# Sorting 50,000 edges on one core: low-bit one-hots with columns innermost, in-column ranks by products, and a share of the scaling on VectorE

## The edit

The one-hots of the low bits get their 16 columns as the innermost dimension, and are compared with an iota that ScalarE has repeated 16 times beforehand. The rank in the column, until now 16 instructions of VectorE that compare, mask and sum a column each, becomes one comparison and one masking of the whole block, with 16 small products on TensorE that add the sums to the looked-up starts in PSUM. The destinations go to memory straight from their own layout instead of by a transpose. Of seven placed columns, two are scaled on VectorE in one comparison and one multiplication, and five by ScalarE. The next block's one-hots are made before the rows of the block are chosen. Cut to its core:

```diff
+BY_VECTOR, PARTS = 2, 6
...
+def by_vector_of(blk):
+
+    return BY_VECTOR if placed_of(blk) == PLACED else 0
...
-        self.lo_hot, self.lo_b = sb("lo_hot", [P, 2, BLK, P], BF16), sb("lo_b", [P, RC], BF16)
-        self.before, self.above = sb("before_p", [P, P], BF16), sb("above", [P, P])
+        self.lo_hot, self.lo_b = sb("lo_hot", [P, 2, P, BLK], BF16), sb("lo_b", [P, RC], BF16)
+        self.iota_x, self.ones_b = sb("iota_x", [P, P, BLK], BF16), sb("ones_b", [P, NT], BF16)
...
-        self.dst_dram = b.dram("dst_rows", [RC, P], U16)
+        self.dst_dram = b.dram("dst_rows", [N_BLK, P, BLK], U16)
...
 def lo_one_hots(e, b, r, blk):
 
     n, c0 = columns_of(blk), blk * BLK
-    return e.tensor_tensor(r.lo_hot[:, blk % 2, 0:n, :], b.iota_b[:, :].unsqueeze(1).to_broadcast([P, n, P]),
-                           r.lo_b[:, c0:c0 + n].unsqueeze(2).to_broadcast([P, n, P]), ALU.is_equal)
+    return e.tensor_tensor(r.lo_hot[:, blk % 2, :, 0:n], r.iota_x[:, :, 0:n],
+                           r.lo_b[:, c0:c0 + n].unsqueeze(1).to_broadcast([P, P, n]), ALU.is_equal)
...
-            e.wait_ge(rows_kept, 2)
+            e.wait_ge(starts, 1)
+            e.dma_start(r.dst_dram.rearrange("k q c -> q k c"), r.own_dst[:, :].rearrange("q (k c) -> q k c", c=BLK)).then_inc(b.s_x, 16)
...
+        @block.scalar
+        def _(e):
+            e.wait_ge(dve, 3)
+            e.copy(r.iota_x[:, :, :], b.iota[:, :].unsqueeze(2).to_broadcast([P, P, BLK])).then_inc(pool, 1)
+            e.copy(r.later, r.above[:, :].unsqueeze(2).to_broadcast([P, P, BLK])).then_inc(pool, 1)
...
+                if blk == 0:
+                    e.wait_ge(pool, 2)
                 if blk >= 2:
                     e.wait_ge(hot_used, blk - 1)
                 lo_one_hots(e, b, r, blk).then_inc(hot_made, 1)
...
-            for bank, rows in ((0, lo_f), (1, r.dst_f)):
-                for k in range(4):
-                    n = min(P, RC - k * P)
-                    last = e.transpose(ps[0:n, bank, k * P:(k + 1) * P], rows[:, k * P:k * P + n], b.ident[:, :])
+            for k in range(4):
+                n = min(P, RC - k * P)
+                last = e.transpose(ps[0:n, 0, k * P:(k + 1) * P], lo_f[:, k * P:k * P + n], b.ident[:, :])
...
-                    last = e.matmul(ps[:, 4, k * NT:(k + 1) * NT], r.lo_hot[:, blk % 2, k, :], r.hi[:, c, :],
+                    last = e.matmul(ps[:, 4, k * NT:(k + 1) * NT], r.lo_hot[:, blk % 2, :, k], r.hi[:, c, :],
...
-            for t, dram in ((r.lo_row, r.lo_dram), (r.dst_row, r.dst_dram)):
+            e.dma_start(r.dst_row[:, blk % 2, :, :].rearrange("p q c -> p (q c)"),
+                        on_all(r.dst_dram[blk].rearrange("q c -> (q c)"))).then_inc(self.row_in[blk % 2], 16)
...
-        r, m0 = self.r, self.placed_before(blk)
-        for i in range(placed_of(blk)):
+        r, m0 = self.r, self.scaled_before(blk)
+        for i in range(placed_of(blk) - by_vector_of(blk)):
...
+        b, r, m0, scaled = self.b, self.r, self.placed_before(blk), placed_of(blk) - by_vector_of(blk)
+            e.wait_ge(*self.hots_made.at(self.hots_before(blk) + self.made_first(blk) + i + 1))
+            if i < scaled:
+                a = self.scaled_before(blk) + i
+                e.wait_ge(*self.scaled.at(a + 1))
+                lanes = [r.scaled[:, a % r.RING, j, :] for j in range(PARTS)]
+            else:
+                lanes = [r.scaled_v[:, blk % 2, :, (i - scaled) * PARTS + j] for j in range(PARTS)]
+            chunks = r.chunk_hot[:, m % (2 * r.RING), :]
+            for j in range(PARTS):
+                last = e.matmul(b.ps[:, self.WORDS + j // 3, 0:NCH], lanes[j], chunks, start=(m == 0 and j % 3 == 0),
...
-                last = e.matmul(self.looks(blk)[:, k // 8, k % 8, :, :].rearrange("e k t -> e (k t)"), r.lo_t[:, blk % 2, k, :],
-                                r.turn[:, blk % 2, k, :, :].rearrange("d k t -> d (k t)"), start=True, stop=True)
-            last.then_inc(self.looked, 1)
+                e.matmul(self.looks(blk)[:, k // 8, k % 8, :, :].rearrange("e k t -> e (k t)"), r.lo_t[:, blk % 2, k, :],
+                         r.turn[:, blk % 2, k, :, :].rearrange("d k t -> d (k t)"), start=(k % 8 == 0), stop=True, skip_group_check=True)
             for k in range(columns_of(blk)):
-                last = e.matmul(b.ps[:, 7, k * NT:(k + 1) * NT], r.lo_hot[:, blk % 2, k, :], r.hi[:, blk * BLK + k, :],
+                last = e.matmul(b.ps[:, 7, k * NT:(k + 1) * NT], r.lo_hot[:, blk % 2, :, k], r.hi[:, blk * BLK + k, :],
                                 start=False, stop=True, skip_group_check=True)
             last.then_inc(self.moved, 1)
+            e.wait_ge(self.ranked, blk + 1)
+            for k in range(columns_of(blk)):
+                last = e.matmul(self.looks(blk)[:, k // 8, k % 8, 0, :], r.earlier[:, :, k], r.ones_b[:, :], start=False, stop=True,
+                                skip_group_check=True)
+            last.then_inc(self.looked, 1)
             if blk == 2:
                 self.order.tensor(e, r.above)
             self.between.tensor(e, blk)
...
-            e.wait_ge(self.ranked, blk + 1)
-            e.tensor_tensor(at(r.pos_i), at(r.pos), at(r.rank), ALU.add).then_inc(self.index, 1)
+            e.tensor_copy(at(r.pos_i), at(r.pos)).then_inc(self.index, 1)
...
-            e.tensor_tensor(r.lane_hot[:, h, 0:n, :], b.iota_b[:, :].unsqueeze(1).to_broadcast([P, n, P]),
-                            r.low_b[:, h, 0:n].unsqueeze(2).to_broadcast([P, n, P]), ALU.is_equal).then_inc(self.hots_made.sem, 1)
+            e.tensor_tensor(r.lane_hot[:, h, 0:scaled, :], b.iota_b[:, :].unsqueeze(1).to_broadcast([P, scaled, P]),
+                            r.low_b[:, h, 0:scaled].unsqueeze(2).to_broadcast([P, scaled, P]), ALU.is_equal).then_inc(self.hots_made.sem, 1)
+            if scaled < n:
+                v = n - scaled
+                wide = lambda t: t[:, :, :].rearrange("p i j -> p (i j)").unsqueeze(1).to_broadcast([P, P, v * PARTS])
+                e.tensor_copy(r.low_x[:, :, :], r.low_i[:, h, k0 + scaled:k0 + n].unsqueeze(2).to_broadcast([P, v, PARTS])).then_inc(self.hots_made.sem, 1)
+                e.tensor_copy(r.part_x[:, :, :], r.parts[:, blk, scaled:n, :, :].rearrange("p i k j -> p i (k j)")).then_inc(self.hots_made.sem, 1)
+                e.wait_ge(*self.hots_made.at(made + 5))
+                e.tensor_tensor(r.same[:, :, 0:v * PARTS], r.iota_x[:, :, 0:v * PARTS], wide(r.low_x), ALU.is_equal).then_inc(self.hots_made.sem, 1)
+                if blk - 2 >= FROM:
+                    e.wait_ge(*self.put.at(self.placed_before(blk - 1)))
+                e.wait_ge(*self.hots_made.at(made + 6))
+                e.tensor_tensor(r.scaled_v[:, h, :, :], r.same[:, :, 0:v * PARTS], wide(r.part_x), ALU.mult).then_inc(self.hots_made.sem, 1)
             for i in range(n):
...
             self.between.vector_early(e, blk)
-            if blk:
-                e.wait_ge(self.ranked, blk)
-            for k in range(n):
-                c = c0 + k
-                last = e.scalar_tensor_tensor(r.same[:, k, :], r.dst_row[:, h, k, :], r.dst_f[:, c:c + 1], r.before[:, :],
-                                              ALU.is_equal, ALU.mult, accum_out=r.rank[:, h, k:k + 1])
-            last.then_inc(self.ranked, 1)
-            choose(blk)
+            if blk and placed_of(blk - 1):
+                e.wait_ge(*self.hots_made.at(self.hots_before(blk)))
+            e.tensor_tensor(r.same[:, :, 0:n], r.dst_row[:, h, :, 0:n], r.own_dst[:, c0:c0 + n].unsqueeze(1).to_broadcast([P, P, n]),
+                            ALU.is_equal).then_inc(self.index, 1)
+            e.wait_ge(self.index, 4 * blk + 1)
+            e.tensor_tensor(r.earlier[:, :, 0:n], r.same[:, :, 0:n], r.later[:, :, 0:n], ALU.mult).then_inc(self.ranked, 1)
             if blk + 1 < N_BLK:
                 one_hots(blk + 1)
+            choose(blk)
```

More of the change, by code:

```diff
@@ L283, in __init__ @@
         self.ctx, self.back, self.film_room = ctx, back, film_room
-        self.rec, self.dst_f = sb("rec", [P, RC, PAIR], I32), sb("dst_f", [P, RC])
-        self.parts, self.chunk_c = sb("code_parts", [P, N_BLK, PLACED, PAIR, 3]), sb("chunk_c", [P, NCH], BF16)
+        self.rec, self.own_dst = sb("rec", [P, RC, PAIR], I32), sb("own_dst", [P, N_BLK * BLK], U16)
+        self.parts = sb("code_parts", [P, N_BLK, PLACED, PAIR, 3])
         self.hi = sb("hi_hot", [P, RC, NT], BF16)
-        self.lo_hot, self.lo_b = sb("lo_hot", [P, 2, BLK, P], BF16), sb("lo_b", [P, RC], BF16)
-        self.before, self.above = sb("before_p", [P, P], BF16), sb("above", [P, P])
+        self.lo_hot, self.lo_b = sb("lo_hot", [P, 2, P, BLK], BF16), sb("lo_b", [P, RC], BF16)
+        self.iota_x, self.ones_b = sb("iota_x", [P, P, BLK], BF16), sb("ones_b", [P, NT], BF16)
+        self.above = sb("above", [P, P])
         self.part_f, self.total = b.part_f, sb("total", [P, NT])
@@ L291, in __init__, with open_tail @@
```

(78 more changed lines are left out.)

## The computation

```python
edge_index = jnp.stack([src, dst])
x = _layernorm(x + _L0_gnn_ref(x, edge_index, edge_type_16, ...), axis=-1)
x = _layernorm(x + _L1_gnn_ref(x, ..., node_type_4, edge_type_8, src, dst), axis=-1)
x = _layernorm(x + _L2_gnn_ref(x, edge_index, L2_gnn_W, L2_gnn_a, L2_gnn_Wo, L2_gnn_bo), axis=-1)
x = _layernorm(x + _L3_gnn_ref(x, L3_gnn_weight, src, dst, edge_type_8, edge_weight), axis=-1)
# inside each layer, for example the last:
agg = jax.ops.segment_sum(h[edge_src] * edge_norm[:, None], edge_rel * N + edge_dst, num_segments=R * N)
```

## Baseline

| | before |
|---|---|
| median of 3 runs | 3538.5 us (3536.12 to 3539.81) |
| the profiled execution's own time | 3537.74 us |
| its span | 3535.9 us |
| TensorE matmuls, busy | 2851.8 us (81%) |
| TensorE weight loads, busy | 1763.1 us (50%) |
| VectorE, busy | 2626.0 us (74%) |
| ScalarE, busy | 2013.6 us (57%) |
| GpSimd, busy | 2197.4 us (62%) |
| mean granted clock, as a share of 2.4 GHz | 0.886 |

### Profiler output for the unedited kernel

How to read it: one execution, slowest core, us unless ns; L and a number is a source line. 1 busy time by engine, 2 the same in 40 slices (tenths; PEclk the granted TensorE clock), 3 DMA queues, 4 the chain that set the end, 5 groups by cost and what they waited for, 6 DMA issues and landing times. The chain is left out here.

```text
span 3535.9 us, 60751 instructions
## 1 busy us (share of the span) xinstructions
PE 2851.8 (81%) x15296; PEld 1763.1 (50%) x15296; DVE 2626.0 (74%) x7281; ACT 2013.6 (57%) x6566; POOL 2197.4 (62%) x2289
## 2 busy tenths in 40 slices
PE   2588769999989797677777768599999987888885
PEld 1444335555556454455555535477777653333332
DVE  9899969999987554788888844599999875444444
ACT  0389945555552354477777743388888843333333
POOL 0677757777766531666666535677777413777774
PEclk9999979999999899799999989799999996555555
DMA  4324458888871588777766734777777634333334
GB/s 126 117 81 118 107 188 262 264 262 263 264 205 38 158 327 357 245 224 213 211 199 203 187 109 183 217 226 227 226 226 224 159 160 178 102 104 104 103 102 102
DMA packets 258015, 651.52 MB, mean 184 GB/s; under 512 B 64011, under 2 KB 112984, under 8 KB 250904
## 3 DMA queue, kind: packets, MB, share of 16 engines
q0 software_dynamic: 141840, 474.50, 44.9%
q1 hardware_dynamic: 115848, 173.15, 15.2%
HBM read 505.49 MB, written 145.27 MB: 184 GB/s over the span
## 5 line engine op out<-in xcount | busy, mean ns | idle before, releaser
L2059 POOL DMA_INDIRECT a_rows<-table,met x568 | 557.3, 981 | 264.1 <-issue 133.7
L3635 PE MATMUL ps<-rows_in,hot_w 128*128 128x256 f32 x832 | 461.6, 667 | 88.1 <-ACT hot_w L3597 42.8
L1275 POOL DMA_INDIRECT rows_in<-table,met x416 | 412.0, 990 | 152.0 <-issue 101.6
L3585 POOL DMA_INDIRECT rows_in<-table,met x416 | 407.3, 979 | 144.1 <-issue 121.5
L3660 DVE TENSOR_TENSOR xs<-xs,ps 128x256 f32 x416 | 175.1, 421 | 306.7 <-PE ps L3635 303.6
L3597 ACT ACTIVATE hot_w<-hot,met 128x128 f32<-128x128 f32 x416 | 166.7, 401 | 376.1 <-PE ps L3635 344.9
L3635 PEld LDWEIGHTS ps<-rows_in,hot_w 128*128 128x128 f32 x832 | 202.9, 299 | 346.8 <-issue 174.1
L778 POOL DMA_INDIRECT records<-rec,rows x241 | 277.0, 1150 | 100.2 <-issue 69.5
L2535 PE MATMUL ps<-a_rows,a_hot 128*128 128x260 f32 x1136 | 316.4, 402 | 19.3 <-DVE acc L2541 13.7
L2059 POOL DMA_INDIRECT xs<-table,met x264 | 258.5, 979 | 114.9 <-issue 62.3
L2541 DVE TENSOR_TENSOR acc<-acc,ps 128x520 f32 x416 | 287.0, 690 | 35.1 <-PE ps L2535 14.2
(11 more groups left out here) (482 smaller groups left out, 6429.3 us busy)
## 6 DMA issues: line engine op xcount, KB each, us to landing
a_hot_t<-one_hots SPq DMA_DIRECT2D x104, 256.0 KB, 4.8
table<-stage SPq DMA_DIRECT2D x25, 1024.0 KB, 3.9
rows_in<-table,met POOLq DMA_INDIRECT x832, 3.8
dst_row<-slot_rows SPq DMA_DIRECT2D x52, 256.0 KB, 5.1
one_hots<-hot_t SPq DMA_DIRECT2D x52, 256.0 KB
by_dst<-lo_rows SPq DMA_DIRECT2D x24, 512.0 KB
by_dst<-dst_rows SPq DMA_DIRECT2D x24, 512.0 KB
a_rows<-table,met POOLq DMA_INDIRECT x568, 3.8
```

The source lines that it names most:

```text
L1275: e.indirect_dma_start(self.rows[:, n % self.RING, 0:2 * D], None, self.table, bass.IndirectOffsetOnAxis(ap=self.b.met[:, n, R_SRC:R_SRC + ...
L2059: e.indirect_dma_start(self.row(n, 0, self.width), None, self.table, bass.IndirectOffsetOnAxis(ap=b.met[:, n, self.word:self.word + 1], ax ...
L3585: e.indirect_dma_start(self.rows[:, n % self.RING, :], None, self.table, bass.IndirectOffsetOnAxis(ap=self.b.met[:, n, R_REL:R_REL + 1], a ...
L3635: e.matmul(b.ps[:, n % self.BANKS, 0:D], self.hot_w[:, n % GRP_H, :], self.rows[:, n % self.RING, :], start=True, stop=True).then_inc(self ...
```

## Forecast, written ahead of the run

VectorE was taken to bound counting, and GpSimd's unchanged scatters to limit ranking's gain: 3538.5 - 26 (counting) - 15 (ranking) = 3497.5, taken as 3499 us for small new waits, between 3484 and 3528 us.

## Measured

New time over old: 0.9833, so faster.

The changed kernel takes 3478.05 us (median of 8 runs, 3475.8 to 3481.98) against 3537.46 us before (8 runs). The ratio is 0.9833, 95% interval 0.9822 to 0.9844: faster by 59 us (1.7%). The span fell from 3535.9 to 3476.9 us, by 59.0 us.

The account below looks back on a forecast made before the run.

Parts of the forecast that it names:

- ranking only 15 us: Ranking pass: scatters stay, and of 30.7 us of GpSimd's waits on VectorE 15.8 remain, so only about 15 us come back.
- the forecast of 39.5: Whole kernel: predicted gain of 39.5 us, from 3538.5 us to 3499 us.
- Counting: Counting pass: bounded by VectorE's one-hots; the new layout takes away about 26 us over 24 blocks.
- The estimate of 1.14 us: One-hot with contiguous 16-bit operands: half the old 2.28 us, between bounds of 0.87 and 2.28 us.
- Strided weights: Counting, milder rival: loads at twice 0.6 us per block eat part of the gain; slower overall 0.08, no separate chance.
- Waits on rows: Ranking: GpSimd waited 30.7 us on VectorE, 15.8 before the first scatter remain; about 15 us can come back.
- 1.6 was forecast for VectorE: Ranking: VectorE's work should fall by 1.6 us per block, after instructions removed and passes added.
- the four added passes: Ranking on VectorE: two 2048-element and two 1536-element passes added, 4.0 us together per block.
- The scatters as a constant: Ranking: GpSimd's scatters stay at 277.0 us busy plus 69.5 us of issue, which limits the gain to about 15 us.

## Looking back

### Why the prediction was too cautious

**The main cause.** The forecast gave ranking only 15 us, because it held GpSimd's scatters at their old 277.0 us. They took 259.2 us, as a one-hot of VectorE that delays them got shorter. The last scatter came 53.0 us sooner: 25 us by the start of the first scatter, 23.9 of them in counting, and 28 us in ranking, where GpSimd waited 13.2 us less for VectorE's rows and its scatters took 17.8 us less, less 3.1 us of issue. With the one-hot set back to 2.28 us in ranking alone, and all else of the change in place, the scatters took 279.1 us and the ratio rose from 0.9833 to 0.9903, about 25 us. So the length of that one-hot decides how long the scatters take, and it is the main part of what ranking gained.

**Two engines had to get shorter together.** That run does not price the scatters by themselves, since VectorE's block grew too, from 13.7 to 14.7 us. An estimate can: the scatters of one trace are put behind the row numbers of another, with 0.3 us of issue between two scatters, and the first of a block no sooner than 0.75 us after its rows. With a trace's own rows and scatters this gives the measured end of the last scatter to 0.1 us. The changed kernel's rows with the old scatters end at 427 us and not at 410: the shorter scatters are worth about 17 us, and without them the gain would have been about 42 us, near the forecast of 39.5. The old rows with the new scatters end at 462 us and not at 463, as GpSimd there waited for the rows of each of the last eight blocks: shorter scatters alone would have gained 1 us. And in the run with the one-hot set back, the changed kernel's scatters would have ended at 429.5 us and not at the measured 430.9: there VectorE's longer block was enough for nearly the whole loss.

**Counting: right.** The forecast was 26 us, from a one-hot that halves; it fell from 2275 to 1220 ns, the 25 one-hots from 54.0 to 30.5 us, and the pass gave 23.9. With the one-hot slowed to 9.21 us in counting alone, ranking's first step moved back by 182.1 us and the run by 181 us, so time in this pass reaches the end. The estimate of 1.14 us was close. The Trainium skill (VectorE: DVE Perf Modes, The perf-mode tier table) gives 1224 ns for a two-tensor pass of 2048 bf16 elements in SBUF, and 2293 ns at half that rate, there for 32-bit elements; the trace agrees with 1220 and 2275 ns.

**Strided weights: feared, and without harm.** The prediction named a way to lose part of this gain: sixteen loads of strided weights at twice their 0.6 us per block would make TensorE the limit of counting. Sixteen products took about 1.16 us per block, almost twice. VectorE's pass of 1.22 us still covered that; TensorE waited 0.17 us per two blocks. In ranking they count: with the sixteen products for the ranks, TensorE is busy all of 30 us and VectorE 29.31; no run here tells which of the two sets the block of 13.7 us.

**Waits on rows: right.** About 15 us were to come back, 13.2 did. The block fell by 1.3 us, from 15.0 to 13.7, where 1.6 was forecast for VectorE; the four added passes took 4.4 us per block and not 4.0.

**The scatters as a constant: the step that failed.** The prediction took 277.0 us busy and 69.5 us of issue as a floor under ranking and so capped its gain at 15 us. The busy time of GpSimd was not its own work alone. In the trace before, a scatter lasts 0.95 us when it is undisturbed and 1.90, 2.61 or 3.21 us when it falls into VectorE's one-hot, the longest when the pass behind the one-hot holds it too; the mean of 1150 ns already held that delay. Two scatters and the passes that held them before, and one after:

```profile
301.49 2.27 DVE L320 TENSOR_TENSOR lo_hot<-iota_b,lo_b 128x2048 bf16<-128x2048 bf16 x1
...
302.69 1.90 POOL L778 DMA_INDIRECT records<-rec,rows  x1 [0.30 <-issue]
...
316.28 2.28 DVE L320 TENSOR_TENSOR lo_hot<-iota_b,lo_b 128x2048 bf16<-128x2048 bf16 x1
318.48 0.68 DVE L1172 TENSOR_TENSOR parts<-rest,parts 128x512 bf16<-128x512 f32 x1
...
316.78 3.21 POOL L778 DMA_INDIRECT records<-rec,rows  x1 [0.30 <-issue]
...
309.59 1.22 DVE L338 TENSOR_TENSOR lo_hot<-iota_x,lo_b 128x2048 bf16<-128x2048 bf16 x1
...
310.16 1.48 POOL L833 DMA_INDIRECT records<-rec,rows  x1 [0.31 <-issue]
```

Each ends 0.83 us behind the pass that held it. Over 0.955 us for each of the 241, the scatters lost about 47 us before and 29 us after. Sorted by the VectorE instruction that ended about 0.83 us before the scatter did, some 28 us of this fell to the one-hot and the pass behind it before, and 11 after; some 6 us before to the rank instructions that are gone; and some 9 us after to the first of the two new rank passes. That is a reading of the times, not an experiment.

**What kind of delay it is.** With the one-hot stretched to 9.2 us, one scatter in almost every block lasted about 9 us and ended some 0.34 us behind it. With ranks by sixteen instructions put into the changed kernel, the scatters took 247.3 us; but these instructions were slower there (925 ns each) and GpSimd waited 174.9 us for rows, so the run does not clear the short ones of the kernel before. With the old one-hot cut into two instructions back to back, nothing improved (277.3 us): 17 scatters began as the first half ended and met only the second, and of five that began in the first half four were held on through the second. What counts for a scatter is how much of VectorE's work on two tensors in SBUF is left when it begins. The Trainium skill (SBUF — State Buffer, SBUF: two separate sides) states that the ports that VectorE and GpSimd share are an exclusive lock: of a VectorE instruction with two SBUF inputs and a GpSimd instruction that reads SBUF, the one that starts first has it for the whole instruction, and the other blocks. The runs agree with the block; that it can outlast one instruction when the next follows at once is what they add. In the changed kernel a scatter that began 0.26 us ahead of a rank pass was held by it all the same and lasted 2.31 us.

**What stays open.** Why a held scatter is let in between two passes in some cases and not in others is not shown. The last 6.1 us, from 3072.9 to 3066.8, fall behind the last scatter. A load of 4.8 MB is issued 0.3 us after that scatter, where it was 1.7 us before; whether it makes the difference was not tried. The change may give less there than this: on another chip the same stretch took 3067.4 us in the kernel before with its one-hot merely cut in two, and 3064.8 to 3066.7 us in three kernels made from the changed one. The price of the rank part by itself was not measured, since undoing it in the new layout made its instructions slower than they had been.

### What to carry to other kernels

Before an engine's busy time is used as a floor, look at its single instructions: if equal ones last 0.95 us here and 1.9 us there, part of the time belongs to another engine and will move when that engine changes. A VectorE pass over two SBUF tensors costs the GpSimd scatter that falls into it about what is left of the pass: 0.5 us here for a pass of 1.22 us, 1.6 us for one of 2.28 us. Where two engines end a stage almost together, the gain needs both to get shorter, and a run that slows one step of the first may slow the second as well. And 16-bit operands should be laid out so that the innermost step of every operand is one element.

### What the hardware showed that was not expected

- A two-tensor pass of 2048 16-bit elements took 1.22 us with contiguous operands, 2.28 us when one operand is repeated innermost, and 9.23 us when output and iota step by 16 elements (32 bytes) and the other operand is repeated: 4.5 ns per element.
- The rank instruction of 128 elements went from 344 to 925 ns, and its accumulator read was recorded at 382 instead of 79 ns, when its columns lay 16 elements apart.
- Weights read in steps of 16 elements made 16 small products take 1.16 instead of 0.60 us.
- A scatter of 0.95 us can be held for more than 8 us by one VectorE instruction.
